# Seven block products for the last two column chunks of a down projection, with the first two chunks parked in DRAM

## The edit

Chunks 2 and 3 go through the seven products too, as a second pass (`ps` = 1) in the order m2, m4, m7, m3, m5, m1, m6. `y2` is halved to two chunks. The finished chunks 0 and 1 (after scaling and residual) are written to DRAM (`y0d`, 4 MB per core) in four transfers of 1 MB, and read back during the second pass into `yr`. The scaling moves from VectorE to GpSimd, and the residual is added by accumulating DMA transfers (`add_x1`) in place of VectorE adds. In the second pass some sums are made in place (`hblk`, `w12`) or on GpSimd. The last product, m6, goes tile by tile, and the norm is split among ScalarE and VectorE.

```diff
+    y0d = nc.dram_tensor("y0d", [128, NT, 1024], F32, kind="Internal").ap()
-    y2 = sb("y2", [2, NT, 1024], F32, 0)
+    y2 = sb("y2", [NT, 1024], F32, 0)
+    yr = [sb("yr0", [4, 1024], F32, 48), sb("yr4", [2, 1024], F32, 38), sb("yr6", [2, 1024], F32, 188)]
-    PRODS = ("m2", "m4", "m7", "m3", "m5", "m6", "m1")
+    PRODS = (("m2", "m4", "m7", "m3", "m5", "m6", "m1"), ("m2", "m4", "m7", "m3", "m5", "m1", "m6"))
+    STEPS = [(ps, p) for ps in range(2) for p in PRODS[ps]]
...
 # TensorE
-        for p in PRODS:
+        for ps, p in STEPS[:-1]:
             hi = 4 if p in ("m2", "m3", "m6") else 0      # banks 4-7, else 0-3
...
-        for ch in (2, 3):        # the plain chunks, mm_d, 704 matmuls
...
+        pe.wait_ge(i6_done, 2 * NP)
+        for t in range(4):
+            pe.wait_ge(free[4 + t], claim(("m6", t, 1), 4 + t))
+            for g in range(NP):
+                for e in range(2):
+                    mm = pe.matmul(bank[4 + t][:], hblk[g, 0, 1][:, e, t * 128:(t + 1) * 128], w12[g][:, e, :],
+                                   start=False, stop=(g == NP - 1 and e == 1), skip_group_check=True)
+            mm.then_inc(full[4 + t], 1)
 # VectorE, inside the second pass
+                if (ps, p) == (1, "m4"):
+                    s6_in_place(g)
+                elif (ps, p) == (1, "m5"):
+                    t6_in_place(g)
...
+                if (ps, p, g) == (0, "m5", 7):
+                    stats_of(0, 1, 0)
...
+                elif (ps, p, g) == (1, "m1", 7):
+                    stats_of(1, 1, 0)
 # VectorE, once m1 has ended
+        for t in range(4):
+            ve.wait_ge(*full_of(("m1", 3, 1)))
+            ve.scalar_tensor_tensor(out=tmp11[t][:], in0=bank[b][:], scalar=1.0, in1=dsb[0][:], ...)
...
+        for t in range(4):
+            ve.scalar_tensor_tensor(out=c_of(t, 1, 1), in0=bank[b][:], scalar=1.0, in1=dsb[1][:], ...)
+        stats_of(1, 0, 1)
+        for tt in range(4):
+            ve.wait_ge(side_done, NP + tt + 1)
+            ve.bn_stats(out=st2[:, tt, 2, :], in_=c_of(tt, 0, 0))
+            moments(tt)
+        for t in range(4):
+            ve.wait_ge(*full_of(("m6", t, 1)))
+            ve.scalar_tensor_tensor(out=tmp22[t][:], in0=bank[b][:], scalar=-1.0, in1=dsb[1][:], ...)
+            ve.wait_ge(d_q22[t // 2], 16)
+            ve.tensor_add(c_of(t, 1, 1), c_of(t, 1, 1), tmp22[t][:])
+            ve.bn_stats(out=st2[:, t + 4, 3, :], in_=c_of(t, 1, 1))
+            moments(t + 4)
+            if t:
+                norm_yr(t + 3)
+        norm_yr(NT - 1)
 # ScalarE, the norm
+        for tt in range(NT):
...          # Ln, Exp, Identity on 128x1
+            if tt < 4:
+                se.wait_ge(d_yr[0], 16)
+                se.activation(out=yr_of(tt), in_=yr_of(tt), func=AF.Identity, ...)
+            se.activation(out=y2[:, tt, :], in_=y2[:, tt, :], func=AF.Identity, ...)
+        se.dma_start(out=out_r[NT - 1][:, 1024:D], in_=y2[:, NT - 1, :])
 # GpSimd
+        def add_x1(ps, half, ch, sem, t0=0, t1=4):
+            rows = slice(4 * half + t0, 4 * half + t1)
+            g.dma_start(out=y2[:, rows, ch * 512:(ch + 1) * 512],
+                        in_=x1f_c[:, rows, (2 * ps + ch) * 512:(2 * ps + ch + 1) * 512],
+                        accum_op=OP.add).then_inc(sem, 16)
+        def scaled(t, half, ch):
+            g.tensor_mul(c_of(t, half, ch), c_of(t, half, ch), dsb[ch][:]).then_inc(mul_done, 1)
...
+        g.wait_ge(*full_of(("m4", 3, 1)))
+        for n in range(NP):
+            g.tensor_add(hblk[n, 1, 1][:], hblk[n, 0, 0][:], hblk[n, 1, 1][:]).then_inc(side_done, 1)
...
+        for t in range(4):
+            g.wait_ge(q_done, t + 1)
+            g.tensor_add(c_of(t, 0, 0), c_of(t, 0, 0), tmp11[t][:]).then_inc(side_done, 1)
+        for h in range(2):
+            g.wait_ge(q_done, 6 + 2 * h)
+            add_x1(1, 1, 1, d_q22[h], 2 * h, 2 * h + 2)
 # SyncE
+        def spill(n, half, ch):
+            sp.wait_ge(d_quad[2 * half + ch], 16)
...
+            sp.dma_start(out=y0d[:, 4 * half:4 * half + 4, ch * 512:(ch + 1) * 512],
+                         in_=y2[:, 4 * half:4 * half + 4, ch * 512:(ch + 1) * 512]).then_inc(d_spill, 16)
...
+        sp.wait_ge(*full_of(("m5", 3, 1)))
+        sp.wait_ge(tw_done, T_N[1, "m1", 8] + 1)
+        sp.dma_start(out=yr[0][:], in_=y0d[:, 0:4, :]).then_inc(d_yr[0], 16)
+        sp.dma_start(out=yr[1][:], in_=y0d[:, 4:6, :]).then_inc(d_yr[1], 16)
+        sp.dma_start(out=yr[2][:], in_=y0d[:, 6:8, :]).then_inc(d_yr[1], 16)
```

More of the change, by code:

```diff
@@ L132, in build_program @@
     sil = [sb("sil%d" % i, [512], F32, 200 + 2 * i) for i in range(2)]
-    y2 = sb("y2", [2, NT, 1024], F32, 0)
-    x1r = sb("x1r", [NT, 512], F32, 184)
-    x1n = sb("x1n", [192], F32, 205.25)
+    y2 = sb("y2", [NT, 1024], F32, 0)
+    yr = [sb("yr0", [4, 1024], F32, 48), sb("yr4", [2, 1024], F32, 38), sb("yr6", [2, 1024], F32, 188)]
+    tmp11 = [sb("tmp11_%d" % t, [512], F32, 176 + 2 * t) for t in range(4)]
+    tmp22 = [sb("tmp22_%d" % t, [512], F32, kb) for t, kb in enumerate((32, 34, 36, 196))]
     dsb = [sb("dsb0", [512], F32, 200), sb("dsb1", [512], F32, 202)]
@@ L191, in build_program @@
     d_gu = [sem("d_gu%d" % s) for s in range(4)]
-    d_dT = [sem("d_dT%d" % s) for s in range(8)]
+    d_quad = [sem("d_quad%d" % q) for q in range(4)]
+    d_q22 = [sem("d_q22_%d" % h) for h in range(2)]
+    d_yr = [sem("d_yr%d" % h) for h in range(2)]
     d_ds = [sem("d_ds%d" % s) for s in range(2)]
-    d_x1r, d_out, d_outs = sem("d_x1r"), sem("d_out"), sem("d_outs")
+    d_out, d_outs = sem("d_out"), sem("d_outs")
     own_done, fold_half, fold_done = sem("own_done"), sem("fold_half"), sem("fold_done")
@@ L280, in build_program, with c_of, yr_of @@
              "m6": ((0, 0), (0, 1), -1), "m1": ((0, 0), (1, 1), 1)}
-    T_N = {(p, g): NP * n + g for n, p in enumerate(p for p in PRODS if p in T_OPS) for g in range(NP)}
-    S_N = {(p, g): NP * n + g for n, p in enumerate(p for p in PRODS if p in S_OPS) for g in range(NP)}
-    G_N = {(p, g): (NP - 1) * n + g + 1 for n, p in enumerate(PRODS) for g in range(NP - 1)}
-    def group_of(key):
[L286 to L290, removed]
+    T_N = {(s, p, g): NP * n + g for n, (s, p) in enumerate(
+        (s, p) for s, p in STEPS if p in T_OPS and (s, p) != (1, "m6")) for g in range(NP)}
+    S_N = {(s, p, g): NP * n + g for n, (s, p) in enumerate(
+        (s, p) for s, p in STEPS if p in S_OPS and (s == 0 or p not in ("m1", "m6"))) for g in range(NP)}
+    G_N = {(s, p, g): (NP - 1) * n + g + 1 for n, (s, p) in enumerate(STEPS) for g in range(NP - 1)}
+    ST_N = {q: 4 * n + 4 for n, q in enumerate(((0, 1, 0), (0, 0, 1), (0, 0, 0), (0, 1, 1), (1, 1, 0), (1, 0, 1)))}
+    def group_of(key):
+        s, p, g = key
+        return (group_done, G_N[key]) if g < NP - 1 else full_of((p, 3, s))
+    def c_of(t, half, ch):
+        return y2[:, t + 4 * half, ch * 512:(ch + 1) * 512]
+    def yr_of(tt):
+        return yr[0][:, tt, :] if tt < 4 else yr[tt // 2 - 1][:, tt % 2, :]
     uses, fills = [0] * 8, [0] * 8
@@ L686, in pe_program @@
                 product("P3", j, w, xb[w], ssum["4"][:, w, :], b22, False)
-        for p in PRODS:
+        for ps, p in STEPS[:-1]:
             hi = 4 if p in ("m2", "m3", "m6") else 0
             for g in range(NP):
-                if p == "m4" and g in (0, NP - 1):
+                if p == "m4" and ps == 0 and g in (0, NP - 1):
                     pe.wait_ge(h_done, 3 * (NJ - 2) if g == 0 else HN)
@@ L694, in pe_program @@
                 if p == "m2":
-                    pe.wait_ge(d_w11[g], 16)
+                    pe.wait_ge(d_w11[g], 16 * (ps + 1))
                 if p in T_OPS:
-                    pe.wait_ge(tw_done, T_N[p, g] + 1)
-                if p in S_OPS:
-                    pe.wait_ge(sw_done, S_N[p, g] + 1)
+                    pe.wait_ge(tw_done, T_N[ps, p, g] + 1)
+                if (ps, p, g) in S_N:
+                    pe.wait_ge(sw_done, S_N[ps, p, g] + 1)
+                elif p == "m1":
+                    pe.wait_ge(side_done, g + 1)
                 for e in range(2):
@@ L702, in pe_program @@
                         if g == e == 0:
[L703 to L705 removed]
+                            pe.wait_ge(free[hi + t], claim((p, t, ps), hi + t))
+                        if (ps, p, g) in S_N:
+                            lhs = sring[S_N[ps, p, g] % 3][:, e, t * 128:(t + 1) * 128]
+                        elif p == "m1":
+                            lhs = hblk[g, 1, 1][:, e, t * 128:(t + 1) * 128]
                         else:
@@ L730, in pe_program @@
-        for ch in (2, 3):
[L731 to L759, removed]
@@ L971, in sum_4, with t_sum @@
             ve.tensor_sub(ssum["4"][:], gq_of(j)[:, :, 1, :], ssum["2"][:]).then_inc(s_done, 1)
-        def t_sum(p, g):
+        def t_sum(ps, p, g):
             x, y, sign = T_OPS[p]
-            n = T_N[p, g]
+            n = T_N[ps, p, g]
             if p == "m4":
-                ve.wait_ge(d_w11[g], 16)
```

(244 more changed lines are left out.)

172 lines of the change are left out of this document (13 added, 159 removed).

## The program it belongs to

```python
# layer 0: attention, residual, norm; then the feed-forward part
g   = einsum('th,ih->ti', x, gate_w) * gate_s      # weights are -1, 0 or 1
u   = einsum('th,ih->ti', x, up_w) * up_s
hdn = silu(g) * u                                  # [tokens, 5632]
out = einsum('ti,hi->th', hdn, down_w) * down_s    # [tokens, 2048]
x   = layernorm(x + out)                           # over the 2048 columns
```

## Where the time went without the edit

| | before |
|---|---|
| time, median of 3 runs | 1203.68 us (1203.13 to 1203.95) |
| profiled execution, its own time | 1205.0 us |
| its span, slowest core (all cores) | 1203.5 us (1200.2 to 1203.5) |
| TensorE busy | 1164.7 us (97%) |
| VectorE busy | 629.0 us (52%) |
| ScalarE busy | 246.6 us (20%) |
| GpSimd busy | 91.2 us (8%) |
| share of TensorE in the chain that ended last | 92% |
| granted TensorE clock, all cores | 0.994 to 0.998 |

### Profiler output for the unedited kernel

How to read it: one execution, slowest core, us unless ns; L and a number is a source line. 1 busy time by engine, 2 the same in 40 slices (tenths; PEclk the granted TensorE clock), 3 DMA queues, 4 the chain that set the end, 5 groups by cost and what they waited for, 6 DMA issues and landing times.

```text
span 1203.5 us, 16553 instructions; the slowest of 8 cores (1200.2 to 1203.5 us)
## 1 busy us (share of the span) xinstructions
PE 1164.7 (97%) x5876; PEld 546.6 (45%) x5876; DVE 629.0 (52%) x923; ACT 246.6 (20%) x403; POOL 91.2 (8%) x166
## 2 busy tenths in 40 slices
PE   4899999899999999999999999999999999999996
PEld 1344445465454444444444444444444444444443
DVE  0033325654687756656575554445444657743545
ACT  0201011333354522222222222222221000000001
POOL 2110000000000000000000000000023101011000
PEclk9999999999999999999999999999999999999999
DMA  9999989965779954755574554355479815486734
GB/s 138 162 227 250 280 170 255 271 193 136 134 217 245 184 97 79 132 88 101 93 130 80 95 108 78 70 95 103 83 106 142 130 26 77 97 193 150 141 130 175
DMA packets 41984, 170.38 MB, mean 142 GB/s; under 512 B 4400, under 2 KB 4656, under 8 KB 29616
## 3 DMA queue, kind: packets, MB, share of 16 engines
q0 software_dynamic: 26912, 100.67, 51.0%
q1 hardware_dynamic: 14576, 67.30, 16.3%
q10 hardware_dynamic: 416, 1.34, 0.3%
HBM read 253.19 MB, written 16.78 MB: 224 GB/s over the span
## 4 chain that ended last, share of the span: by engine, by line
PE 92%; DMA 4%; DVE 1%; issue 1%; ACT 0%; POOL 0%; DVEq 0%; ACTq 0%; POOLq 0%; SPq 0%
PE pb L631 41%; PE pb L721 13%; PE pb L712 11%; PE pb L317 8%; PE pb L313 6%; PE pb L552 3%; PE pb L523 2%; PE pb L474 2%; PE pb L406 2%; DMA wk<-wkd 2%; DMA xch<-xT 1%; DMA stg<-prd 1%; PE pb L370 1%; PE pb L385 1%; PE pb L411 1%
## 5 line engine op out<-in xcount | busy, mean ns | idle before, releaser
L631 PE MATMUL pb<-x1T,gq 128*128 128x512 f16 x864 | 192.7, 379 | 0.0
L631 PE MATMUL pb<-tsum,ssum 128*128 128x512 f16 x704 | 159.1, 379 | 0.0
L721 PE MATMUL pb<-dT,h 128*128 128x512 bf16 (+2 forms) x732 | 152.2, 371 | 0.0
L631 PEld LDWEIGHTS pb<-x1T,gq 128*128 128x128 bf16 x864 | 84.6, 98 | 101.9
L313 PE MATMUL pb<-xch,wk 128*128 128x512 bf16 x384 | 89.6, 395 | 20.3 <-DMA xch<-xT 20.3
L721 PEld LDWEIGHTS pb<-dT,h 128*128 128x128 bf16 x732 | 71.3, 98 | 81.0
L631 PEld LDWEIGHTS pb<-tsum,ssum 128*128 128x128 bf16 x704 | 68.9, 98 | 83.1
L938 DVE TENSOR_TENSOR partg<-pb,partg 128x512 f32<-128x512 f32 x60 | 41.4, 690 | 108.8 <-PE pb L631 107.3
L317 PE MATMUL pb<-wv,xch 128*128 128x512 bf16 x448 | 98.2, 379 | 0.0
L770 DVE TENSOR_TENSOR vv<-pb,bvb 128x512 bf16<-128x512 f32 x28 | 19.3, 690 | 120.1 <-PE pb L317 120.1
L1469 ACT ACTIVATE partg<-partg,gsc 128x512 f32<-128x512 f32 x66 | 47.7, 722 | 165.9 <-DVE partg L938 165.9
(11 more groups left out here) (155 smaller groups left out, 1220.5 us busy)
## 6 DMA issues: line engine op xcount, KB each, us to landing
gq<-gud POOLq DMA_DIRECT2D x44, 1024.0 KB, 11.4
stg<-wqd SPq DMA_DIRECT2D x16, 1024.0 KB, 24.8
stg<-prd SPq DMA_DIRECT2D x16, 1024.0 KB, 11.4
xch<-xT POOLq DMA_DIRECT2D x31, 512.0 KB, 17.8
w<-dnd POOLq DMA_DIRECT2D x44, 256.0 KB, 8.4
dT<-dnd POOLq DMA_DIRECT2D x22, 512.0 KB, 7.5
y<-xq SPq DMA_DIRECT2D x8, 1024.0 KB, 8.1
x1fd<-y SPq DMA_DIRECT2D x8, 1024.0 KB, 5.5
```

The costliest lines, as they stand in the source:

```text
L631: mm = pe.matmul(bank[b][:], lhs[:, k * 128:(k + 1) * 128], rhs(k), start=(start and k == 0), stop=(k == 7), skip_group_check=not start)
L721: return pe.matmul(bank[b][:, 0:hi - lo], row[inner(pos), tt // 4][:, (tt % 4) * 128:(tt % 4 + 1) * 128], dT[s % 8][:, pos % 4, lo:hi], st ...
```

## A guess before measuring

The prediction took TensorE, busy all 20.00 us of a stretch, as the limit. Its terms, -18.7 + 1.5 + 1 + 8 = -8 us, gave 1195.5 us, 8 times in 10 between 1189 and 1204.

## Measured

The edit cost 3.9% of the run time.

| | before | after |
|---|---|---|
| time, median of 4 runs each | 1203.41 us (1203.11 to 1203.95) | 1250.93 us (1249.67 to 1251.4) |
| ratio to before | | 1.0393, 95% interval 1.0375 to 1.0411 |
| span of the slowest core | 1203.5 us | 1249.2 us |
| last matmul ends (of the span) | 1194.3 us | 1222.8 us |
| from there to the end | 9.2 us | 26.4 us |

The kernel is 4% slower. The span of the slowest core (core 0 in both) grew by 45.7 us: TensorE ends 28.5 us later although it has 88 matmuls fewer, and 17.2 us more follow behind it.

What follows compares the result with a forecast made beforehand.

Steps and rivals of the forecast that it cites:

- 88 matmuls fewer, 18.7 us: Chunks 2 and 3 on TensorE: 616 matmuls in place of 704, at 0.213 us each 18.7 us less, all on the path.
- About 1.5 us where the product m1 waits for ScalarE to copy m5's results out of the same banks: Start of m1 in the second pass: four copies of 0.60 us stand before it, little hidden, adding about 1.5 us.
- With GpSimd computing beside it I allow 1 us of TensorE waits: Second pass, with VectorE nearly full in m7 and m5: 1 us of TensorE waits allowed for GpSimd computing beside it.
- VectorE's load: In m7, 22 sums of 0.69 us plus four joins, some 17.9 us of 18.7; m5 as much.
- its way to slower: GpSimd holds VectorE: TensorE waits 10 us in m7, m3, m5; transfers stretch the end 5 us: 1210 us; slower: chance 0.14.
- 8 us more behind the last matmul: End of the kernel: norm and last store finish 17 us behind m6, 8 us more than before.
- the prediction's own count: Norm after m1: ScalarE starts some 10 us behind, ends some 32 us behind; last store about 4 us, 36 us altogether.
- the 8 MB of stores as just carried by the norm's pace: All 8 MB of output leave in the last 25 us, which overlapped stores at 4.4 us per MB can just carry.
- The sum: Whole kernel: -18.7 + 1.5 + 1 + 8 = -8 us, so 1195.5 us; faster by over 0.2% had chance 0.8.

## Review

### Why the prediction was wrong

The main cause: the change gives GpSimd elementwise arithmetic (scalings, eleven sums of hidden values, late adds), and while GpSimd runs it, VectorE's sums of two operands in SBUF, the on-chip memory, stand still. One sum that takes 0.69 us lasted 24.18 us beside eleven GpSimd sums in a row, and TensorE, which lives on these sums, waited 38.8 us in all and lost 1.5 to 2.1 us more at half clock behind each of five of its waits. With all that arithmetic cut to 8 columns the changed kernel took 1209.9 us in place of 1250.9. With eleven such GpSimd sums alone added to the old kernel it took 1225.8 us in place of 1203.0.

- **88 matmuls fewer, 18.7 us: right.** With GpSimd's arithmetic cut, TensorE took 272.2 us from its first block product to its last matmul in place of 287.5 us (medians of the cores). That is 15.3 us less; of the other 3.4 us, 2.1 us are waits, and no row explains the rest.
- **About 1.5 us where the product m1 waits for ScalarE to copy m5's results out of the same banks: too high.** Waits for ScalarE's copies come to 0.6 us in three places, 0.2 us of it at m1.
- **"With GpSimd computing beside it I allow 1 us of TensorE waits": this is the step that failed.** VectorE's load was summed from durations that the old trace shows, and in that trace GpSimd does no arithmetic. No row there could give the price; it was set at 1 us and was 38.8 us of waits and about 9 us more at half clock. Without GpSimd's arithmetic the allowance would have been near: 2.1 us of waits. The prediction named this very mechanism as its way to slower, but priced it at 10 us, and gave any slowdown a chance of 0.14. The Trainium skill, "SBUF — State Buffer", section "Who interferes with whom", says that a VectorE instruction with two inputs in SBUF contends with a GpSimd instruction that reads SBUF, while one with at most one such input, outside VectorE's two-port modes, does not; the traces agree (VectorE's additions with one input in PSUM kept 0.68 us beside GpSimd's scalings). The Trainium skill, "SBUF — State Buffer", section "SBUF: two separate sides", has whichever of the two starts first hold the shared ports for the whole instruction; here one VectorE sum was held through eleven consecutive GpSimd instructions, 22.8 us when they were added to the old kernel. In one place of the changed kernel each GpSimd instruction first had to wait for a VectorE result, and there the two took turns, one instruction each, with VectorE's at 1.74 us. Spread out so that VectorE's sums fit between, the same eleven cost 16 us less (1234.8 us).
- **8 us more behind the last matmul: too low.** It was 17.2 us, and 22.0 us with GpSimd's arithmetic cut (31.2 us against 9.2). By the prediction's own count ScalarE starts the norm 10 us behind m1 and ends it after 32 us, and the last store takes 4 us; in the changed kernel it was 13 us, 38 us and 7 us. Two effects stood in full only in its way to slower, at 5 us, and not in the sum. The read-back of 4 MB slows the accumulating transfer of the residual, for which VectorE then waited 8.2 us in the kernel with GpSimd's arithmetic cut: leaving the read-back out too gave 8.3 us (1201.6 us). And the prediction took the 8 MB of stores as just carried by the norm's pace; they are close to being the limit themselves. With ScalarE's large norm operations cut to 8 columns, also on top of GpSimd's arithmetic, the last of them began 16.2 us behind the last matmul in place of 21.6 us, the stores took 9 us each to land in place of 4 to 5, and the kernel ended only 2 us sooner. The old kernel issued its first store at 1158.4 us, 36 us ahead of the last matmul; the new one at 1221.8 us, 1 us ahead of it.
- **The sum.** Predicted 1195.5 us, measured 1250.9. Even with GpSimd's arithmetic gone the change is 0.6% slower: the 15.3 us saved on TensorE are spent at the end. Part of that lies in the plan of the change, by its code and not by a run: every tile's norm needs m1 of the second pass, which ends 18.7 us ahead of the last matmul.

What stays open: what sets the end once the norm is fast was read from the stores' rate (about 300 GB/s) and not tried by taking stores away; whether VectorE has room for the scalings and sums that GpSimd took over was not tried, nor was a read-back that starts after the residual's transfers.

### What to carry to other kernels

An idle engine is not free: before moving work to GpSimd, see which VectorE operations with two operands in on-chip memory run at that time and how deep the buffer behind them is, and don't issue GpSimd arithmetic in an unbroken run beside sums that TensorE waits for; in the one place where each GpSimd instruction waited for a VectorE result first, the two took turns. When a scheme gives all results late, price the stores as a block of their own: volume over the rate that the trace shows, from the moment the first result can be ready. A durations table from a trace holds only for the neighbours that were running in it; a new neighbour is a term of its own.

### What the runs showed of the hardware

- A held VectorE operation appears in the trace as a long operation, not as idle time: VectorE was "busy" for all 24.00 us of the stretch in which it finished one sum. A busy share or a mean (1152 ns) hides this; the greatest duration (24182 ns) shows it.
- Behind five waits, of 2.0 to 21 us, TensorE ran at a granted clock of 0.50 (1.2 GHz) for 3 to 4 us, which cost 1.5 to 2.1 us each time, little more behind the longest than behind the shortest; behind three others, of 1.5, 2.1 and 2.5 us, it went on at full speed at once.
- VectorE's statistics (one operand) kept under 0.7 us each beside a GpSimd sum of 2.44 us, in the kernel with the eleven sums spaced out.
- The hold spanned whole runs of GpSimd instructions that had to wait for nothing in between: 5.55 us for one VectorE sum beside four scalings of 4.93 us, 24.18 us beside eleven sums of 23.32 us. Where each of four scalings waited for a VectorE result, VectorE's sums lasted 1.74 us each and ran in turn with them.
